# The other batch's norm copies and the first inverse denominators, placed behind the second pair's first maxima

**Profile.** One profiled execution on the slowest core, in us unless ns is written; L12 is line 12 of the kernel. 1 busy time (PEld: TensorE's weight loads), 2 busy tenths in 40 slices (PEclk: granted clock), 3 DMA queues, 4 the chain that ended last, 5 costly groups with the idle time before them and its releaser, 6 DMA issues.

```text
span 249.1 us, 4477 instructions; the slowest of 8 cores (246.5 to 249.1 us)
## 1 busy us (share of the span) xinstructions
PE 236.8 (95%) x1432; PEld 157.1 (63%) x1432; DVE 183.9 (74%) x622; ACT 158.4 (64%) x488; POOL 120.6 (48%) x116
## 2 busy tenths in 40 slices
PE   7999999789999999989999999899999999999995
PEld 5777665456655758455766575555667665666865
DVE  2777899868966885988565649796674996645694
ACT  2257348486667366667678766878668478585473
POOL 1124747790949567855261705443816070224434
PEclk9999999997999999999999999999999999999999
DMA  5990000000000000000000000000000000000011
GB/s 115 328 319 27 0 0 1 3 0 1 0 3 1 0 3 1 1 0 3 0 3 0 0 4 0 1 0 3 0 1 3 0 0 3 1 0 4 0 32 53
DMA packets 4342, 5.69 MB, mean 23 GB/s; under 512 B 608, under 2 KB 2912, under 8 KB 4192
## 3 DMA queue, kind: packets, MB, share of 16 engines
q1 hardware_dynamic: 3616, 5.18, 6.7%
q10 hardware_dynamic: 704, 0.24, 0.4%
HBM read 4.89 MB, written 0.52 MB: 22 GB/s over the span
## 4 chain that ended last, share of the span: by engine, by line
PE 66%; DVE 12%; ACT 9%; POOL 5%; DMA 3%; issue 3%; SPq 1%; DVEq 0%; POOLq 0%
PE banks L564 14%; PE banks L578 12%; PE banks L601 11%; PE banks L634 6%; ACT probs L820 4%; PE banks L413 4%; DVE probs L1185 3%; PE banks L416 3%; DMA probsT<-in_L_ffn_Wo_dram 3%; PE banks L414 3%; PE banks L535 3%; PE banks L614 2%; PE banks L539 2%; PE banks L536 2%; DVE rot L1143 2%
## 5 line engine op out<-in xcount | busy, mean ns | idle before, releaser
L820 ACT ACTIVATE probs<-probs,negmax 128x512 f32<-128x512 f32 (+3 forms) x128 | 70.5, 555 | 21.9 <-DVE negmax L1185 21.9
L1185 DVE CUSTOM_DVE_ANT_0 probs<-banks,causal 128x512 f32<-128x512 f32 (+3 forms) x128 | 56.0, 486 | 30.9 <-PE banks L564 30.9
L832 ACT ACTIVATE probsT<-banks 128x512 f32<-128x512 f32 (+3 forms) x128 | 48.6, 435 | 31.5 <-PE banks L578 31.2
L1356 POOL TENSOR_TENSOR rot<-rot,tables 128x512 f32<-128x512 f32 x30 | 38.4, 1280 | 59.1 <-DVE rot L1143 57.9
L578 PEld LDWEIGHTS banks<-ident,probs 128*128 128x128 f32 x320 | 35.4, 142 | 30.1 <-issue 15.1
L564 PE MATMUL banks<-rot 64*128 64x512 f32 (+3 forms) x256 | 47.5, 470 | 3.5 <-ACT probsT L832 3.1
L578 PE MATMUL banks<-ident,probs 128*128 128x128 f32 x320 | 47.1, 282 | 0.1
L1362 POOL TENSOR_TENSOR rot<-rot 128x512 f32<-128x512 f32 x30 | 39.0, 1301 | 2.4
L601 PE MATMUL banks<-probsT,V 128*64 128x128 f32 (+3 forms) x256 | 38.2, 439 | 0.0
L564 PEld LDWEIGHTS banks<-rot 64*128 64x128 f32 x256 | 21.0, 187 | 20.5 <-ACT probsT L832 11.0
L820 ACT ACTIVATION_READ_ACCUMULATOR probs<-probs,negmax 128x1 f32 x128 | 24.6, 192 | 0.0
(11 more groups left out here) (108 smaller groups left out, 342.4 us busy)
## 6 DMA issues: line engine op xcount, KB each, us to landing
wn<-in_L_attn_W_qkv_dram SPq DMA_DIRECT2D x1, 1024.0 KB, 9.9
probsT<-in_L_ffn_Wi_dram SPq DMA_DIRECT2D x2, 256.0 KB, 5.2
probsT<-in_L_ffn_Wo_dram SPq DMA_DIRECT2D x2, 256.0 KB, 7.7
wn<-in_L_attn_W_qkv_dram SPq DMA_DIRECT2D x1, 512.0 KB, 11.0
WoT<-in_L_attn_W_o_dram SPq DMA_DIRECT2D x1, 512.0 KB, 11.2
tables<-in_cos_q_dram SPq DMA_DIRECT2D x1, 256.0 KB, 8.1
tables<-in_sin_q_dram SPq DMA_DIRECT2D x1, 256.0 KB, 7.9
tables<-in_cos_k_dram SPq DMA_DIRECT2D x1, 256.0 KB, 8.1
```

The source lines that it names most:

```text
L820: ex = act.activation(probs[:, a, cols], probs[:, a, cols], ACT.Exp, scale=-1.0, bias=negmax[:, a, i:i + 1], accum_out=den[:, p % 2, i, a: ...
L832: cp = act.activation(probsT[:, a, 0:i + 1, i * P:(i + 1) * P], of.rearrange("p (j c) -> p j c", c=P), ACT.Copy)
L1185: mx = dve.tensor_tensor_reduce(probs[:, a, cols], unit_bank(pair, u, a)[:, at:at + (i + 1) * P], causal[:, S - (i + 1) * P:S], -1.0, 3e38 ...
L1356: pool.tensor_tensor(rot[:, r, n + 1, :], rot[:, r, n + 1, :], tables[:, n + 1, :], ALU.mult).then_inc(sin_done, 1)
```

**Old kernel.**

| what | us |
|---|---|
| three executions | 250.92, 249.19, 250.47 |
| median | 250.47 |
| profiled execution, its own time | 250.9 |
| its span, slowest core (6) | 249.1, mean granted clock 0.993 |
| core 1 | 249.1, clock 0.993 |
| the other six cores | 246.5 to 247.5, clock 0.999 to 1.000 |
| TensorE busy | 236.8 (95% of the span) |
| vector engine busy | 183.9 (74%) |
| ScalarE busy | 158.4 (64%) |
| GpSimd busy | 120.6 (48%) |

**Computes.**

```python
x = x + 0.5 * ffn(layernorm(x), Wr, Wi, Wo)      # 8 experts, softmax router, the top 2 kept
x = x + attn(layernorm(x), W_qkv, W_o)           # 16 heads of 64, rotary on 32, causal softmax
x = x + 0.5 * ffn(layernorm(x), Wr, Wi, Wo)

def attn(x, W_qkv, W_o):
    qkv = einsum('bsm,qhdm->bqhsd', x, W_qkv)    # then rotary on the first 32 of q and k
    scores = einsum('bhqd,bhkd->bhqk', Q, K)
    scores = where(causal, -inf, scores) / sqrt(64)
    out = einsum('bhqk,bhkd->bhqd', softmax(scores), V)
    return einsum('bsh,dh->bsd', out.transpose(0, 2, 1, 3).reshape(B, S, H * 64), W_o)
```

**Patch.** In the first batch's second pair (p = 1) the vector engine takes the maxima of unit 0 first, then the full copy of the other batch's norm, then the reciprocal of pair 0's denominators (with its widening), and makes the low part only behind the maxima of unit 1. ScalarE makes the high part behind the exponentials of unit 0. For every expert norm the bank is now free for TensorE when the full copy is done, and the low part is counted by a semaphore of its own.

```diff
-READER = {"V": "act", "R": "act", "L1": "act", "L2": "act"}
+READER = {"T1": "full", "T2": "full", "V": "act", "R": "act", "L1": "act", "L2": "act"}
...
-        self.read = {who: Counts([u for u in units if reader_of(u) == who]) for who in ("act", "dve")}
+        self.read = {who: Counts([u for u in units if reader_of(u) == who]) for who in ("act", "dve", "full")}
...
-                            pe.wait_ge(shared_read_act if free[0] == "act" else shared_read_dve, free[1])
+                            pe.wait_ge({"act": shared_read_act, "dve": shared_read_dve, "full": full_done}[free[0]], free[1])
...
                     def both_parts(w, b, sh):
 
-                        pe.wait_ge(shared_read_dve, shared.read["dve"]("T" + w, b, sh))
+                        if w:
+
+                            pe.wait_ge(low_done, routes("L" + w, b, sh))
+                        else:
+
+                            pe.wait_ge(shared_read_dve, shared.read["dve"]("T", b, sh))
...
                             route_exps(b, p, "mid", first, last)
                             exps(b, p, 0)
+                            if first and p == 1:
+                                high("1", b, 1)
...
                             copy_pt(b, 0, p, 1, (1,))
-                            run(extras(p, "late", first, last), b, first)
+                            if started:
+                                run(extras(p, "late", first, last), b, first)
...
-                    def low(w, b, sh, between=lambda: None):
-
-                        o = bank_of("T" + w, b, sh)
+                    def full(w, b, sh):
+
+                        dve.tensor_copy(xT_full[:, :], bank_of("T" + w, b, sh)).then_inc(full_done, 1)
+
+                    def low(w, b, sh):
+
                         if w:
-                            dve.tensor_copy(xT_full[:, :], o).then_inc(full_done, 1)
-                            between()
 
                             dve.wait_ge(full_done, routes("L" + w, b, sh))
-                            o = xT_full[:, :]
+                            o, done = xT_full[:, :], low_done
+                        else:
+                            o, done = bank_of("T", b, sh), shared_read_dve
 
                         dve.wait_ge(high_done, norms("T" + w, b, sh))
-                        dve.tensor_tensor(xT_lo[w][:, :], o, xT_hi[w][:, :].bitcast(F32), ALU.subtract
-                                          ).then_inc(shared_read_dve, 1)
+                        dve.tensor_tensor(xT_lo[w][:, :], o, xT_hi[w][:, :].bitcast(F32), ALU.subtract).then_inc(done, 1)
...
                             maxima(b, p, 0)
+                            if first and p == 1:
+                                full("1", b, 1)
+                                invert(b, 0, 0)
                             own(b, p, "a", first, last)
                             if started and more:
                                 rotate(b, nsh, pn, 0)
                             run(extras(p, "mid", first, last), b)
                             maxima(b, p, 1)
+                            if first and p == 1:
+                                low("1", b, 1)
...
-                            invert(b, 0, p)
+                            else:
+                                invert(b, 0, p)
                             own(b, p, "f", first, last)
-                            run(extras(p, "late", first, last), b)
+                            if started:
+                                run(extras(p, "late", first, last), b)
```

More of the change, by code:

```diff
@@ L320, in build @@
                 asem(n) for n in ("shared_ready", "shared_read_act", "shared_read_dve"))
-            stats_done, agg_done, eps_done, rstd_done, xn_done, high_done, full_done = (
-                asem(n) for n in ("stats_done", "agg_done", "eps_done", "rstd_done", "xn_done", "high_done", "full_done"))
+            stats_done, agg_done, eps_done, rstd_done, xn_done, high_done, full_done, low_done = (
+                asem(n) for n in ("stats_done", "agg_done", "eps_done", "rstd_done", "xn_done", "high_done", "full_done",
+                                  "low_done"))
             g_top, g_cmp, g_mul, g_add, g_rank, g_take, g_tot, g_inv, g_pick, g_scaled, g_over = (
@@ L1246, in run @@
                             if kind[0] == "T":
+                                if kind[1:]:
+                                    full(kind[1:], b, sh)
                                 low(kind[1:], b, sh)
@@ L1270, in prologue @@
                         norm_apply("1", 0, 0)
+                        full("1", 0, 0)
                         low("1", 0, 0)
```

**Outcome.** Run time went down by 0.56%.

| | before | after |
|---|---|---|
| median of 20 executions, us | 250.76 | 249.08 |
| lowest to highest | 249.19 to 252.18 | 247.96 to 251.86 |
| ratio, 95% interval | | 0.9944 (0.9927 to 0.9961) |
| profiled execution's own time, its span | 250.9, 249.1 | 249.37, 247.6 |
| TensorE busy in the span | 236.8 | 236.2 |

By the ratio the kernel is faster by 0.56%, 1.4 us (the two medians of the table lie 1.7 us apart); 1.1% and 247.8 us were forecast, and the time lies inside the range but the gain is about half of what the sum said.

The account below looks back on a forecast made before the run. The vector engine's order was taken as the bound where the change acts, with TensorE not full; TensorE's idle time capped the gain. 250.47 - 2.3 (idle time) - 0.4 (clock spell) = 247.8 us, range 246.0 to 250.1.

Parts of the forecast that it names:

- The maxima start 3.58 us sooner: First batch, second pair: its first maxima, at 47.21 us before, may start at about 43.6 us, 3.58 us sooner.
- The reciprocal costs 0.55 us from start to start and the full copy 0.68, so the next chain gains 2.35: Both now stand between the second pair's first maxima and its second unit's maxima: 3.58 - 0.55 - 0.68 = 2.35 us gained.
- The low part moves off the chain: On the vector engine, the low part (1.66 us) moves behind the second unit's maxima, off the chain.
- The key projection needs the bank only when the full copy is done: TensorE's key projection needs the norm's bank only from about 45.5 us, when the full copy is done.
- TensorE takes up its idle time of 2.3 us, and the gain lasts to the end: TensorE takes up at most 1.32 us plus 0.98 us at 53.07 us; busy without gaps from 53.1, it keeps the gain.
- The half-clock spell may vanish, nearly even odds, 0.4 us for it: Slow core's clock of 0.80 and 0.84 in 53.1 to 63.0 us may vanish with fewer gaps; nearly even odds, 0.4 us.
- The slower side: a denser start draws the low clock on for longer: Slower case, chance 0.07: a second low-clock spell costs 1.8 us, two more than the 2.3 gained; time 252 us.

**Why the prediction came out too high in its gain.**

**Main cause.** The kernel is 0.56% faster because the second pair's first maxima start 3.60 us sooner, and with them the whole chain of that pair. It is not 1.1% faster, first, because the change won 1.6 us in that chain and not the 2.35 us forecast: of the instructions moved into it, one was held by GpSimd. The widening copy of the inverse denominators takes 0.43 us when free; behind the first maxima it met a GpSimd product and took 1.26 us. With the same instructions in another order, the inversion ahead of those maxima, it took 0.43 us again, and the kernel took 247.86 us, ratio 0.9879 against 0.9944. Not all of that is the hold itself: 0.35 us of the 0.83 was still there at pair 3's first maxima, and that order also left TensorE almost without the 1 us of idle time in pair 1 that, on some cores, a spell at half clock follows (mean granted clock 0.993). Second, two disturbances, that spell and a race between the vector engine and GpSimd in pair 2, each kept some cores 1.2 to 1.3 us late, and the slowest core sets the time.

- *The maxima start 3.58 us sooner.* Right: 43.81 instead of 47.21 us, with this core 0.20 us later in all its work, thus 3.60; behind pair 0's first maxima they come at 9.46 instead of 13.06 us.
- *The reciprocal costs 0.55 us from start to start and the full copy 0.68, so the next chain gains 2.35.* This step failed. Reciprocal and widening copy took 1.40 us from start to start (45.62 to 47.02), the full copy 0.60. The length was read off the old place, where the copy met only the last 0.06 us of a GpSimd product. The sum by the lengths measured is 3.60 - 0.60 - 1.40 = 1.60 us, and the second unit's maxima did start 1.6 us sooner. The kernel before held the hint: its low part's 1.66 us was a hold too, for it takes 0.71 us when free. The change took one hold out of the chain and put another one in. The Trainium skill, page "SBUF — State Buffer", section "SBUF: two separate sides", says that the vector engine and GpSimd share one port pair as an exclusive lock: a two-port copy, or a vector instruction with two SBUF inputs against a GpSimd instruction that reads SBUF, stands until the other's instruction is over. The trace agrees, at 0.43 against 1.26 us for the copy and 0.19 against 1.32 us for a short product, and in the other direction too: the GpSimd addition took 1.34 us behind a short product that was first, and 1.28 where it was first itself.
- *The low part moves off the chain.* Right: it now stands behind the second unit's maxima. Even at 1.42 us, in the kernel with the inversion first, the third unit's scores waited for ScalarE's copies and not for it.
- *The key projection needs the bank only when the full copy is done.* Right, and needed: with the bank freed by the low part TensorE stood for 4.39 us and the kernel took 253.75 us. By itself, in the old order, the early release was worth nothing (ratio 1.0005).
- *TensorE takes up its idle time of 2.3 us, and the gain lasts to the end.* Failed in its size, right in that the rest lasted. The 0.98 us ahead of the third unit's scores stayed (0.99 us); between 43 and 61 us TensorE was busy for 16.9 us instead of 15.4 (core 7), so it took up 1.5 us. Of 1.6 us won in pair 1, 1.38 us reached pair 3's first maxima and then the end on cores without further trouble. Even with the copy free (the inversion first) 1.73 us reached pair 3 and not 2.3: TensorE still stood for 0.36 us ahead of the key projection.
- *Not foreseen at all: a race in pair 2.* The gate chain's "chosen" product and a GpSimd addition start within 10 ns of each other. Three of the six full-clock cores lost it, took 1.32 instead of 0.19 us, and came to pair 3 1.2 us later than the others. The race stands in the kernel before as well; none of its eight profiled cores lost it, and whether the change raised the odds is not shown. The metric is the slowest of eight cores, so one lost race can set it: core 6, at full clock, was the slowest (247.6 us) in the profiled execution, and the slower of the two cores with the half-clock spell ended at 247.3. With GpSimd's addition made to wait for the gates, all eight cores came to pair 3 35.9 us behind pair 0 (35.95 and 37.17 before that), and the ratio was 0.9913 instead of 0.9944, with intervals that touch.
- *The half-clock spell may vanish, nearly even odds, 0.4 us for it.* It stayed: on 29 of 152 cores, in 15 of 19 executions; before, on 53 of 240 cores, in 29 of 30. By pair 3's first maxima it has cost a core 1.5 us before and 1.3 us after. The sum took 1.8 us for its price (a span against the median of its die, in which the cores' different starts are mixed) and 0.4 us for its odds. It hangs on the idle time of TensorE in pair 1: with the 1 us gap filled by products of zeros it was seen on 1 of 80 cores, and with the inversion first, which leaves almost no gap, on none of 32; in the old order with the early release alone, where TensorE stood for 1.42 us instead of 0.98, it was on 37 of 80, where the kernel before beside it had it on 34 of 168.
- *The slower side: a denser start draws the low clock on for longer.* Wrong in its sign: more idle time in pair 1 brings the spell (all 24 cores with the 4.39 us stand), and denser work keeps it away.

With the inversion first and GpSimd's addition made to wait, the kernel took 247.63 us, next to the 247.8 us forecast for the change itself. That nearness is luck, as the terms differ: undisturbed cores came to pair 3 1.73 us sooner than before (35.60 against 37.33 us) and not 2.3, and the slowest core lost its half-clock spell, 1.5 us, where 0.4 us was counted.

**What to carry to other kernels.**

When an instruction moves, its old length does not move with it: for each vector-engine operation between SBUF tiles, look at what GpSimd runs at the new time, and compare its length with that of the same operation elsewhere in the trace; a factor of 2 to 7 is a hold. Where the metric is the slowest of several cores, read all cores, by marks behind a common event, and count how often each disturbance occurs, since one that is on one core in five was on some core in 15 of 19 executions here. Two such disturbances hide each other: with one taken away, the other still made the slowest core late in some executions. An idle microsecond on TensorE can cost more than itself if a spell at half clock follows it.

**What the runs showed of the hardware.**

- A vector product of 32 columns, 0.19 us when free, took 1.3 us or 0.19 us, when a GpSimd instruction on SBUF tiles started within 10 ns of it; the time stamps, 10 ns apart, do not tell which it will be, but the length of the GpSimd instruction tells afterwards: 1.34 us where the product was first, 1.28 where it was not. A scalar-tensor-tensor of 4 columns, 0.15 us on most cores, took 1.23 us on core 3 beside a GpSimd product that had started 0.12 us earlier. Reciprocals of 4 and 8 columns beside such instructions took 0.18 to 0.20 us, and the products from PSUM 0.68 us, whether GpSimd was running or not.
- In the changed kernel the granted clock fell to 0.61 on average in 53 to 57 us (a part at 1.2 GHz, the rest at 2.4 GHz) though TensorE had been busy for 2.45 of the 3 us ahead and its single waits were 1 us at most, and it did so on some cores and not on others with the same work: core 4, busy for 2.47 of the same 3 us, kept 1.00. The Trainium skill, page "TensorE: Matmul & The Clock Gate", Part 1 ("The HAM clock gate"), says that the gate's window is free-running and does not reset when a kernel starts; that would explain why the cores differ, but no run here shows it.
